# Three edits to a decoder layer: early loads for the cross attention, four chunk buffers in it, and an expert loop of eight tiles

**Profiler page.** One profiled execution on the slowest core, in us unless ns is written; L12 is line 12 of the kernel. 1 busy time (PEld: TensorE's weight loads), 2 busy tenths in 40 slices (PEclk: granted clock), 3 DMA queues, 4 the chain that ended last, 5 costly groups with the idle time before them and its releaser, 6 DMA issues. The chain is left out here.

```text
span 1582.4 us, 31581 instructions
## 1 busy us (share of the span) xinstructions
PE 1427.2 (90%) x10070; PEld 1004.8 (63%) x10071; DVE 978.9 (62%) x2241; ACT 798.8 (50%) x1641; POOL 683.3 (43%) x724
## 2 busy tenths in 40 slices
PE   3799999999968989978999999999962999999997
PEld 2455655556537878865555555555432888888886
DVE  3677677776716768747877777777622444444443
ACT  1266565655634556533665665666531444444443
POOL 4345454444213435344556666656431233333333
PEclk9799999999989999988999999999975999999999
DMA  7533332333123666544334444444576233333331
GB/s 130 162 95 95 102 103 82 93 97 102 58 62 110 218 202 214 197 159 129 94 103 135 127 137 131 142 125 130 185 286 222 49 52 51 54 52 53 54 52 30
DMA packets 182150, 184.87 MB, mean 117 GB/s; under 512 B 49425, under 2 KB 160401, under 8 KB 181009
## 3 DMA queue, kind: packets, MB, share of 16 engines
q1 hardware_dynamic: 158752, 148.43, 31.3%
q0 software_dynamic: 13296, 17.09, 6.3%
q10 hardware_dynamic: 9984, 17.85, 3.4%
HBM read 109.92 MB, written 74.26 MB: 116 GB/s over the span
## 5 line engine op out<-in xcount | busy, mean ns | idle before, releaser
L1017 DVE TENSOR_REDUCE self_maxes<-self_row 128x1 f32<-128x384 f32 (+3 forms) x352 | 214.2, 638 | 95.4 <-PE self_row L519 94.4
L1017 DVE TENSOR_REDUCE ffn_maxes<-ffn_row 128x1 f32<-128x384 f32 (+3 forms) x352 | 216.2, 636 | 84.9 <-PE ffn_row L519 83.6
L696 ACT ACTIVATE ffn_probs<-ffn_key 128x512 f32<-128x512 f32 (+1 forms) x352 | 186.3, 558 | 95.0 <-PE ffn_key L531 91.7
L696 ACT ACTIVATE self_probs<-self_key 128x512 f32<-128x512 f32 (+1 forms) x352 | 185.6, 558 | 96.0 <-PE self_key L531 92.4
L1783 POOL DMA_INDIRECT out_dram<-expert_result,expert_meta x71 | 110.5, 1557 | 259.1 <-issue 109.1
L1138 POOL TENSOR_SCALAR_AFFINE_SELECT self_probs<-self_probs 128x512 f32<-128x512 f32 x128 | 80.5, 635 | 162.4 <-ACT self_probs L696 162.3
L516 PE MATMUL self_row<-k_rows,self_q_rows 96*128 96x384 bf16 (+3 forms) x512 | 131.3, 309 | 15.3 <-DMA k_rows<-self_parts 11.6
L516 PE MATMUL ffn_row<-k_rows,ffn_q_rows 96*128 96x384 bf16 (+3 forms) x512 | 132.4, 312 | 12.1 <-DVE ffn_maxes L1017 8.6
L1841 ACT ACTIVATE expert_hidden_t_hi<-expert_ht 128x512 fp32r<-128x512 f32 x71 | 42.5, 598 | 187.0 <-PE expert_ht L1804 187.0
L531 PE MATMUL ffn_key<-ffn_q_rows,k_rows 98*128 98x256 bf16 (+3 forms) x512 | 128.7, 305 | 5.1 <-DMA ffn_q_rows<-ffn_max 3.6
L531 PE MATMUL self_key<-self_q_rows,k_rows 98*128 98x256 bf16 (+3 forms) x512 | 127.1, 301 | 3.1 <-DMA self_q_rows<-self_max 1.7
(11 more groups left out here) (334 smaller groups left out, 3721.9 us busy)
## 6 DMA issues: line engine op xcount, KB each, us to landing
split_weights<-y_sb SPq DMA_DIRECT2D x64, 256.0 KB, 2.6
hidden_w<-split_weights ACTq DMA_DIRECT2D x8, 2048.0 KB, 14.6
self_q_rows<-self_parts SPq DMA_DIRECT2D x192, 64.0 KB, 2.3
k_rows<-self_parts SPq DMA_DIRECT2D x192, 64.0 KB, 2.3
y_sb<-in_L_ffn_w_dram SPq DMA_DIRECT2D x48, 256.0 KB, 3.3
ffn_q_rows<-ffn_parts SPq DMA_DIRECT2D x192, 64.0 KB, 2.3
k_rows<-ffn_parts SPq DMA_DIRECT2D x192, 64.0 KB, 2.3
y_sb<-sorted_rows SPq DMA_DIRECT2D x71, 128.0 KB, 2.1
```

What stands on the lines that cost most here:

```text
L696: act.activation(probs[g % 2][:, at:at + len(heads) * n], key_ps[(u + g) % 2][:, 0:len(heads) * n], ACT.Exp, scale=DK ** -0.5).then_inc(ex ...
L1017: dve.tensor_reduce(maxes[g % 2][:, heads[0]:heads[-1] + 1, qt], row_ps[step % ROW_BANKS][:, 0:len(heads) * n].rearrange("p (h n) -> p h n ...
```

**Starting point.**

| what | value |
|---|---|
| time, median of 3 | 1582.01 us (1578.89 to 1583.6) |
| the profiled execution's own time | 1584.18 us |
| its span in the trace | 1582.4 us |
| mean granted TensorE clock | 0.955 of full speed |
| TensorE busy | 1427.2 us, 90% of the span |
| VectorE, ScalarE, GpSimd busy | 978.9, 798.8, 683.3 us |
| DMA from queue q1 | 148.43 MB, 31.3% of the 16 engines' span |

**Computes.**

```python
# x, ctx_1024: (8, 512, 256) float32; 16 heads of 16; 8 experts, 2 per token, hidden 512
def xattn(query, key, value, Wq, bq, Wk, bk, Wv, bv):
    q = einsum('bnd,ed->bne', query, Wq) + bq
    k = einsum('bnd,ed->bne', key, Wk) + bk
    v = einsum('bnd,ed->bne', value, Wv) + bv
    return einsum('bqk,bkd->bqd', softmax(einsum('bqd,bkd->bqk', q, k)), v)

def moe_ff(x, gate_w, w1, w2, w3):              # x: (4096, 256) after reshape
    top, idx = top_k(x @ gate_w, 2)
    weight = sum(one_hot(idx, 8) * softmax(top)[..., None], axis=1)
    h = silu(einsum('td,edh->eth', x, w1)) * einsum('td,edh->eth', x, w2)
    return einsum('etd,te->td', einsum('eth,ehd->etd', h, w3), weight)

x = x + causal_attention(layernorm(x))          # 16 heads, its own weights
x = x + xattn(layernorm(x), ctx_1024, ctx_1024, ...)
h = layernorm(x, ln1_scale, ln1_shift);  x = x + causal_attention(h)
h = layernorm(x, ln2_scale, ln2_shift);  x = x + moe_ff(h)
```

**Patch.** The three weights and the first two contexts of the cross attention are loaded by SyncE in the drain of the first attention, on semaphores of their own; only the biases are still loaded in the cross block, and TensorE waits for the weights alone. The chunks get four load buffers and three pairs of halves, and a load goes out four chunks ahead. Of the 48 chunks two go to each of 16 of the first 28 slots, and one to each of the last four. The normalisation of the next phase's first sequence is made three to four slots earlier in the cross attention. The experts' loop holds eight tiles, and in it the register with the expert of the output tile is read just before the products that use it.

```diff
@@ attention_phase (SyncE)
                     for g, row, key, pv in slots(c, kind):
+                        if (c, g) == (NSEQ, 1):
+                            for dst, src, loaded in loads_ahead:
+                                sp.dma_start(dst, src).then_inc(loaded, 16)
...
-NEXT_STATS, NEXT_MEAN, NEXT_NORM = ((2, 2), (2, 3), (3, 2), (3, 3)), (4, 2), ((5, 2), (5, 3), (6, 2), (6, 3))
+NEXT_STATS, NEXT_MEAN, NEXT_POWERS, NEXT_NORM = ((1, 2), (1, 3), (2, 2), (2, 3)), (3, 2), (3, 3), ((4, 2), (4, 3), (5, 2), (5, 3))
...
@@ cross_phase
-        whole = [spare[:, i * HID:(i + 1) * HID] for i in range(2)]
+        WHOLE, HALVES = 4, 3
+        whole = [spare[:, i * HID:(i + 1) * HID] for i in (0, 1, 13)] + [sb("whole3", [P, HID])[:]]
         halves = [[spare[:, (2 + 2 * i + k) * HID:(3 + 2 * i + k) * HID].bitcast(F32R) for k in range(2)] for i in range(2)]
+        halves.append([sb(f"halves2{k}", [P, HID], F32R)[:] for k in range(2)])
...
         def chunks_upto(slot):
-            return slot + slot // 2
+            last = (NSEQ - 1) * TT
+            return slot + min(slot, last) * (CHUNKS - NSEQ * TT) // last
...
             def _(sp):
-                for src, dst in zip((w["wq"], w["wk"], w["wv"]), w_rows):
-                    sp.dma_start(dst[:], src.rearrange("(c p) n -> p c n", p=P)).then_inc(weights_in, 16)
                 for src, dst in ((w["bq"], bq), (w["bk"], bk)):
                     sp.dma_start(dst[:], src.rearrange("(c p) -> p c", p=P),
-                                 allow_slow_non_contiguous=True).then_inc(weights_in, 16)
-                sp.dma_start(bv_row[:], w["bv"].rearrange("(o n) -> o n", o=1).to_broadcast([P, D])).then_inc(weights_in, 16)
-                sp.dma_start(ctx_in_sb[0], ctx_dram[0].rearrange("(t p) d -> p t d", p=P)).then_inc(ctx_loaded[0], 16)
-                sp.dma_start(ctx_in_sb[1], ctx_dram[1].rearrange("(t p) d -> p t d", p=P)).then_inc(ctx_loaded[1], 16)
+                                 allow_slow_non_contiguous=True).then_inc(bias_in, 16)
+                sp.dma_start(bv_row[:], w["bv"].rearrange("(o n) -> o n", o=1).to_broadcast([P, D])).then_inc(bias_in, 16)
                 def load_whole(n):
-                    wait(sp, whole_low, n - 1)
+                    wait(sp, whole_low, n - WHOLE + 1)
...
-                load_whole(0)
-                load_whole(1)
+                for n in range(WHOLE):
+                    load_whole(n)
...
                             store_halves(n)
-                            if n + 2 < CHUNKS:
-                                load_whole(n + 2)
+                            if n + WHOLE < CHUNKS:
+                                load_whole(n + WHOLE)
...
             def _(pe):
-                pe.wait_ge(weights_in, W_ALL)
+                pe.wait_ge(w_rows_in, 3 * 16)
...
             def _(act):
-                act.wait_ge(weights_in, W_ALL)
+                act.wait_ge(bias_in, BIAS_ALL)
...
                         for n in chunks_of(c * TT + qt) if score else ():
-                            act.wait_ge(whole_in[n % 2], (n // 2 + 1) * 16)
-                            wait(act, halves_out[n % 2], n // 2 * 32)
-                            act.activation(halves[n % 2][0], whole[n % 2], ACT.Copy).then_inc(whole_high, 1)
+                            act.wait_ge(whole_in[n % WHOLE], (n // WHOLE + 1) * 16)
+                            wait(act, halves_out[n % HALVES], n // HALVES * 32)
+                            act.activation(halves[n % HALVES][0], whole[n % WHOLE], ACT.Copy).then_inc(whole_high, 1)
...
@@ expert_phase
-            with eng.Fori(0, (MT - 7) // 4) as i:
-                for m in range(4):
-                    emit(i * 4 + (4 + m), m % 2, m)
+            with eng.Fori(0, (MT - 7) // 8) as i:
+                for m in range(8):
+                    emit(i * 8 + (4 + m), m % 2, m % 4)
...
-                    e_hid, e_out = (expert(tile) if tile is not None else None for tile in (hid, out))
+                    e_hid = expert(hid) if hid is not None else None
...
                     if out is not None:
+                        e_out = expert(out)
                         pe.wait_ge(ht_done, out + 1)
...
@@ decoder_layer
+        _, cross_w_rows, cross_ctx_rows = cross_inputs(y_sb)
+        loads_ahead = [(dst, a["L0_xattn_" + n].rearrange("(c p) n -> p c n", p=P), route["cross_w_in"])
+                       for n, dst in zip(("Wq", "Wk", "Wv"), cross_w_rows)]
+        loads_ahead += [(dst, a["ctx_1024"][i].rearrange("(t p) d -> p t d", p=P), route["cross_ctx_in"][i])
+                        for i, dst in enumerate(cross_ctx_rows)]
```

More of the change, by code:

```diff
@@ L244, with attention_phase @@
 AHEAD_IN = 8 * 16
-def attention_phase(nc, mem, rest, consts, x_sb, k_rows, values, name, w, x_dram=None, y_sb=None, out_dram=None, route=None):
+def attention_phase(nc, mem, rest, consts, x_sb, k_rows, values, name, w, x_dram=None, y_sb=None, out_dram=None, route=None, loads_ahead=()):
     first = x_dram is not None
@@ L1231, with cross_inputs @@
 CROSS_STEPS = 3
-NEXT_STATS, NEXT_MEAN, NEXT_NORM = ((2, 2), (2, 3), (3, 2), (3, 3)), (4, 2), ((5, 2), (5, 3), (6, 2), (6, 3))
+NEXT_STATS, NEXT_MEAN, NEXT_POWERS, NEXT_NORM = ((1, 2), (1, 3), (2, 2), (2, 3)), (3, 2), (3, 3), ((4, 2), (4, 3), (5, 2), (5, 3))
+def cross_inputs(y_sb):
+    spare = y_sb[:].rearrange("p t d -> p (t d)")[:, TT * ROW:NT * ROW]
+    return (spare, [spare[:, (10 + i) * HID:(11 + i) * HID].rearrange("p (c n) -> p c n", c=KC) for i in range(3)],
+            [spare[:, (6 + 2 * i) * HID:(8 + 2 * i) * HID].rearrange("p (t d) -> p t d", t=TT) for i in range(2)])
 def cross_phase(nc, mem, rest, consts, x_sb, y_sb, w, ctx_dram, past_sems, w_hidden, w_out, split_dram, out_split_dram, route, w_next):
@@ L1260, in pair @@
             return [early(f"{n}_{part}", shape, F32R) for part in ("hi", "lo")]
-        spare = y_sb[:].rearrange("p t d -> p (t d)")[:, TT * ROW:NT * ROW]
-        w_rows = [spare[:, (10 + i) * HID:(11 + i) * HID].rearrange("p (c n) -> p c n", c=KC) for i in range(3)]
+        spare, w_rows, ctx_in_sb = cross_inputs(y_sb)
         route["w_loaded"] = w_rows
@@ L1271, in cross_phase @@
         hn, ht = early("hn", [P, TT, D]), pair("ht", [P, KC, SEQ])
-        ctx_in_sb = [spare[:, (6 + 2 * i) * HID:(8 + 2 * i) * HID].rearrange("p (t d) -> p t d", t=TT) for i in range(2)]
         ctx_t = pair("ctx_t", [P, KC, SEQ])
@@ L1284, in cross_phase @@
         out_ps = psum("out", 1)[0]
-        weights_in, w_full, w_high, w_ready = sem("weights_in"), sem("w_full"), sem("w_high"), sem("w_ready")
+        bias_in, w_full, w_high, w_ready = sem("bias_in"), sem("w_full"), sem("w_high"), sem("w_ready")
         turn_high, misc_high, bias_added = sem("turn_high"), [sem(f"misc_high{i}") for i in range(3)], sem("bias_added")
-        ctx_loaded = [sem(f"ctx_loaded{i}") for i in range(2)]
+        w_rows_in, ctx_loaded = route["cross_w_in"], route["cross_ctx_in"]
         ln_steps, rstd_done = sem("ln_steps"), sem("rstd_done")
@@ L1294, in cross_phase @@
         passed = consts["passed"]["dve"]
-        W_ALL = 6 * 16
-        whole = [spare[:, i * HID:(i + 1) * HID] for i in range(2)]
+        BIAS_ALL = 3 * 16
+        WHOLE, HALVES = 4, 3
+        whole = [spare[:, i * HID:(i + 1) * HID] for i in (0, 1, 13)] + [sb("whole3", [P, HID])[:]]
         halves = [[spare[:, (2 + 2 * i + k) * HID:(3 + 2 * i + k) * HID].bitcast(F32R) for k in range(2)] for i in range(2)]
-        whole_in, halves_out = [sem(f"whole_in{i}") for i in range(2)], [sem(f"halves_out{i}") for i in range(2)]
+        halves.append([sb(f"halves2{k}", [P, HID], F32R)[:] for k in range(2)])
+        whole_in, halves_out = [sem(f"whole_in{i}") for i in range(WHOLE)], [sem(f"halves_out{i}") for i in range(HALVES)]
         whole_high, whole_low = sem("whole_high"), sem("whole_low")
@@ L1304, in chunks_upto @@
         def chunks_upto(slot):
-            return slot + slot // 2
-        assert chunks_upto(NSEQ * TT) == CHUNKS
+            last = (NSEQ - 1) * TT
+            return slot + min(slot, last) * (CHUNKS - NSEQ * TT) // last
+        assert chunks_upto(NSEQ * TT) == CHUNKS and CHUNKS % HALVES == 0
         def chunks_of(slot):
@@ L1338, in _ @@
             def _(sp):
-                for src, dst in zip((w["wq"], w["wk"], w["wv"]), w_rows):
-                    sp.dma_start(dst[:], src.rearrange("(c p) n -> p c n", p=P)).then_inc(weights_in, 16)
                 for src, dst in ((w["bq"], bq), (w["bk"], bk)):
                     sp.dma_start(dst[:], src.rearrange("(c p) -> p c", p=P),
-                                 allow_slow_non_contiguous=True).then_inc(weights_in, 16)
-                sp.dma_start(bv_row[:], w["bv"].rearrange("(o n) -> o n", o=1).to_broadcast([P, D])).then_inc(weights_in, 16)
-                sp.dma_start(ctx_in_sb[0], ctx_dram[0].rearrange("(t p) d -> p t d", p=P)).then_inc(ctx_loaded[0], 16)
```

(32 more changed lines are left out.)

**Estimate beforehand.** TensorE was taken to be busy 90% of the span, so only its idle time could be won: 7.5 + 4 + 1.5 + 1.5 + 2.4 = 16.9 us, giving 1565 us, range 1556 to 1575.

**Outcome.** Faster: a run takes 1.4% less time than it did.

The changed kernel takes 1555.78 us (median; 1554.79 to 1558.4), the one before 1580.45 us on the same chip. The ratio is 0.9855, 95% interval 0.9834 to 0.9876: faster by 1.2 to 1.7%, 24.7 us between the medians. The profiled execution of the changed kernel took 1558.4 us, its span is 1556.6 us, 25.8 us shorter than before.

The account below looks back on a forecast made before the run.

Parts of the forecast that it names:

- Start of the cross attention: TensorE idles 9.06 us there until the last weight and bias loads land; loading weights in the earlier drain wins 7.5 us.
- the transposes could begin right after the barrier: Start of the cross attention: with weights loaded in the drain, transposes start at about 463.6 us, 8.0 us earlier.
- the biases would be half a microsecond late at most: Start of the cross attention: ScalarE needs the biases some 5 us later; they are there, or half a microsecond late.
- The slots in between: Cross attention slots between its start and end, which wait seldom: 1.5 us added to the gain.
- End of the cross attention: Last slots, ScalarE waiting 9.3 us for chunks: 4 of TensorE's 5.2 us output-bank waits and 1.5 of 2.8 at the barrier go.
- one chunk a slot: Last slots of the cross attention: one chunk each, loaded four ahead, removes 4 us of output-bank waits and 1.5 at the barrier.
- Experts: Idle time before the expert loop's first transposes, 6.7 us in 23 pieces: eight back edges fewer win about 2.4 us.
- the price of back edges: Expert loop: 6.7 us of idle time in 23 pieces before the first transposes, 0.29 us each.
- The way in which it could have ended slower: Expert loop: doubled body leaves the engine, eight iterations wait for code, 48 us, time 1613 us; chance of slower 0.06.

**Why the direction and the places were right and two terms of the sum were wrong.**

The forecast was a gain of 16.9 us from three idle stretches of TensorE, and 1565 us, within 1556 to 1575. Measured are 1555.78 us against 1580.45, so 24.7 us and a ratio of 0.9855 (0.9834 to 0.9876), and 25.8 us less in the profiled spans. The direction and the three places were right. The gain was nearly half as large again as the sum: two terms were far too small, one of them because it named the wrong cause. The median lies just under the range as written; applied to the 1582.01 us that the forecast started from, the ratio gives 1559.1 us, inside it. That owes more to the width of the range than to the sum.

**Main cause.** The kernel is faster because waits in three places are gone. First, at the start of the cross attention TensorE waited 9.06 us for weights and biases: with the loads and the wait for the biases put back into the block, the kernel takes 1563.92 us against 1555.78, so 8.1 us. Second, chunk loads held ScalarE: on one chip, with the old spread of the chunks, two load buffers with two pairs of halves take 1564.89 us and four with three pairs 1555.39, so 9.5 us; with the new spread, on the first chip, it is 4.8 us. Third, a register read ahead of each expert tile's first transposes: the experts' tiles take 337.2 us instead of 343.1, so 5.9 us less, and all of it stays when the loop goes back to four tiles. With the 9.5 us the three come to 23.5 of the 24.7 us; as each was measured beside other edits, this sum doesn't show that nothing else took part.

**Start of the cross attention: 7.5 us forecast, 6.9 seen in the trace up to the first row maximum.** The step that the transposes could begin right after the barrier held: 463.37 us instead of 471.62. The forecast that the biases would be half a microsecond late at most was too mild: ScalarE waited 3.29 us for the last bias. The wait cost little, as the transposes before it ran faster (1.06 us for eight at a granted clock of 1.00, against 1.97 us at 0.50). From the first key product to the first row maximum it then took 1.2 us longer than before, with products 0.43 us apart up to 475.8 us of the span, at a granted clock of 0.50. Three other runs with the same code at the start had a wait for the bias of 2.1 to 3.1 us and gained 7.2 to 8.0 us, so the term as a whole was right. What the forecast didn't separate: before, the last weight had landed at about 467.8 us, and only the last bias at 471.6, so nearly half of the 8 us come from no longer waiting for biases, and the rest from the early loads. This is read from the landings; no run has one without the other.

**The slots in between: 1.5 us forecast, 7.6 seen.** This is the term that was most mis-sized. It was taken from how seldom TensorE waited there, and that missed what a single late chunk load cost. What stands behind a chunk in ScalarE's program waits too: in one slot of the kernel before, ScalarE stood 4.64 us for a chunk load, TensorE 2.81 us behind it, and then the granted clock was 0.54 and 0.50 over the next 6 us. That slot and the next took 18.9 us, and 13.2 us in the changed kernel, so 5.7 us in one place. With two buffers and the old spread, but the other edits kept, ScalarE stood 2.71 us and TensorE 0.87 us there, the granted clock stayed at 1.00, and the two slots took 14.2 us. ScalarE's waits for chunk loads added up to 40.3 us in 25 pieces over the cross attention; after there is none. Most of these 40 us cost nothing: with two buffers and the new spread 30.6 us of them were back and the kernel lost only 4.8 us. What counts is whether a wait outlasts the slack in its slot.

**End of the cross attention: 5.5 us forecast (4 for the slots, 1.5 for the barrier), 6.6 seen.** The mechanism was right: TensorE's waits for the output bank fell from 5.2 to 2.0 us, and the one at the barrier from 2.8 to 0.9 us. But the forecast gave one chunk a slot a share in the slots. With the old spread put back and four buffers kept, the slots had the same length, 176.9 us in all from the first row maximum to the last, and only what follows the last one took longer, by 2.5 us, 1.8 of it the wait at the barrier (2.7 us instead of 0.9). The spread works on the last stores; the buffers work on the slots.

**Experts: 2.4 us forecast, 5.9 seen.** Here the step itself was wrong. The forecast took the idle time before a tile's first transposes, 6.7 us in 23 pieces, as the price of back edges, 0.29 us each, and counted eight back edges fewer. The loop of four tiles with the later register read has no gap at all (337.1 us for the tiles, 337.2 after, 343.1 before). The loop of eight tiles with both reads first has it at its seven back edges (5.03 to 5.08 us for a tile instead of 4.81, 339.6 us in all). So the gap needs the back edge and the two reads ahead of the transposes together; moving one read behind them hides the back edge, and the doubled loop then brings nothing. The price was low as well: the loop of before has 15 back edges, and 5.9 us are 0.39 us for each. Why two reads there cost time and one does not was not measured.

**The way in which it could have ended slower did not come.** If the doubled loop body had to be fetched again at each back edge, the forecast's other end was 1613 us. In the changed kernel the tiles are 4.81 or 4.82 us apart also over the back edges. The Trainium skill ("Runtime: NRT & Kernel Launch", Instruction fetch mechanics) gives TensorE room for 2,048 instructions and warns of a stall when a taken branch leaves the held window; the trace agrees in so far as no stall is seen at eight tiles.

**What stays open.** With two buffers and the old spread, but early loads, the earlier normalisation and the new expert loop, the cross attention's slots took 182.9 us, 4.3 us less than before. The difference lies mainly in the one late load told of above, which was milder there. Whether the earlier normalisation or only the shift of the loads against each other did that was not tried; no run undoes the normalisation alone. Nor does a run separate the load buffers from the pairs of halves: the waits that came back are all put down to loads, but one instruction waits for both, and the trace names only the later.

**To carry to other kernels.**

A background load that an engine handles in its program order needs enough buffers that the engine never waits for it. The sum of such waits is no measure of the loss: 30.6 us of them cost 4.8 us in one run, while around a single one of 4.64 us, which outlasted the slack and left TensorE idle until its clock fell, two slots were 5.7 us longer than without it. An engine's first instructions should wait only for what they use: here the transposes of weights had waited for biases, by the landings nearly half of their wait. In a loop, look at the register reads between the back edge and the first real instruction, and move those that it doesn't need behind it, before unrolling further.

**What was unexpected in the hardware.**

The second attention, which no edit touches, took between 521.9 and 527.2 us in the eight profiles (from its first product with the norm's shift to the first transposes of expert rows). The time of one execution therefore can't tell differences of 2 or 3 us: a single execution with both registers read first came out at 1555.17 us, though its expert tiles took 2.4 us longer than the changed kernel's, whose median is 1555.78. They had to be read from the stretch itself.

A bias row of 1 KB, broadcast to 128 partitions (128 KB in the view of the transfers) and issued at 464.27 us ahead of four chunk loads of 256 KB, let its waiters go on only at 468.9 us, 4.6 us after its issue. In three other runs with the same code it was 3.4 to 4.4 us.
